# Three bf16 parts in place of two fp32r parts for the operands of a recurrence, and the engines that make them

## What was changed

`front` cuts each row of xn into three bf16 parts: ScalarE makes the first and the second, GpSimd subtracts for the rest and for the third. The low part of x, GpSimd's before, is VectorE's, and the copy of the statistics goes from VectorE to ScalarE. `projections` cuts B into three bf16 parts. `scan` drives with 48 bf16 rows (six pairs of parts for eight batches) in place of 32 fp32r rows, with each group's rows at the same partitions; the mask is bf16 and applied group by group, x_rows isn't cleared any more, and the loads of x come before the wait for the clearing.

```diff
-WINDOWS = (0, 1, 0)
-B_PARTS = (0, 0, 1)
-SPACING = 4
-KR = SPACING * GB
-ROWS = 4 * KR
+ORDER = (1, 0, 2)
+PAIRS = [(1, 0), (0, 0), (1, 1), (0, 1), (0, 2), (2, 0)]
+WINDOWS = (0, 0, 1)
+SPANS = [(0, 0, 16, 0), (1, 0, 16, 1), (2, 0, 8, 2), (2, 8, 8, 0)]
+KR = GB * len(PAIRS)
+ROWS = 64 + KR
...
-            def round_xn(n, quad, p, r):
+            def cut_first(n, quad, p, r):
                 act.wait_ge(s["xn_ready"], n + 1)
-                reached(act, parts_out[r % 2], 128 * quad + 64 * (r // 2))
-                nc.scalar.activation(high[:, r % 2], xn[:, r], ACT.Copy).then_inc(s["high_ready"], 1)
+                reached(act, parts_out[r], 96 * quad)
+                nc.scalar.activation(parts[:, r, 0], xn[:, r], ACT.Copy).then_inc(s["part1"], 1)
+
+            def cut_second(n, quad, p, r):
+                act.wait_ge(s["rest1"], n + 1)
+                nc.scalar.activation(parts[:, r, 1], rest[:, r % 2], ACT.Copy).then_inc(s["part2"], 1)
...
                 silu(q, par, 2 * b)
+                if lagged(q, par, b, 4):
+                    cut_second(*lagged(q, par, b, 4))
                 if lagged(q, par, b, 2):
                     scale(*lagged(q, par, b, 2))
                 if is_main(q):
                     tap0(q, 2 * b + 1)
                 if lagged(q, par, b, 3):
-                    round_xn(*lagged(q, par, b, 3))
+                    cut_first(*lagged(q, par, b, 3))
...
-            def split_xn(n, quad, p, r):
-
-                pool.wait_ge(s["high_ready"], n + 1)
-                nc.gpsimd.tensor_tensor(low[:, r % 2], xn[:, r], high[:, r % 2].bitcast(F32), ALU.subtract).then_inc(s["low_ready"], 1)
+            def cut_rest(n, quad, p, r):
+
+                pool.wait_ge(s["part1"], n + 1)
+                reached(pool, s["part3"], n - 1)
+                nc.gpsimd.tensor_tensor(rest[:, r % 2], xn[:, r], parts[:, r, 0], ALU.subtract).then_inc(s["rest1"], 1)
+
+            def cut_third(n, quad, p, r):
+
+                pool.wait_ge(s["part2"], n + 1)
+                nc.gpsimd.tensor_tensor(parts[:, r, 2], rest[:, r % 2], parts[:, r, 1], ALU.subtract).then_inc(s["part3"], 1)
...
             def slot(q, par, b, j):
+                if lagged(q, par, b, 4):
+                    cut_third(*lagged(q, par, b, 4))
                 if lagged(q, par, b, 2) and is_main(q):
                     n, quad, p, r = lagged(q, par, b, 2)
                     shifted(pool, nc.gpsimd, n, quad, r)
                 if lagged(q, par, b, 3):
-                    split_xn(*lagged(q, par, b, 3))
+                    cut_rest(*lagged(q, par, b, 3))
                 if lagged(q, par, b, 1):
                     root(*lagged(q, par, b, 1))
-                if b == 2 and not (isinstance(q, int) and q >= NQ - 1):
-                    split_x(q + 1, 1 - par)
...
-        x_rows = m.sb("x_rows", [ROWS, 2, TB * 512], F32R)
-        b_rows = m.sb("b_rows", [ROWS, 2, TB, P], F32R)
+        x_rows = m.sb("x_rows", [ROWS, 2, GP, TB * 512], BF16)
+        b_rows = m.sb("b_rows", [ROWS, 2, GP, TB, P], BF16)
+        mask = m.sb("mask", [ROWS, P], BF16)
...
-                op = nc.gpsimd.tensor_tensor(b_rows[:, par], b_rows[:, par].bitcast(F32), over(k["pick_mask"][:].unsqueeze(1), [ROWS, TB, P]), ALU.mult)
+                for g in range(GP):
+                    op = nc.gpsimd.tensor_tensor(b_rows[:, par, g], b_rows[:, par, g], over(mask[:].unsqueeze(1), [ROWS, TB, P]), ALU.mult)
                 op.then_inc(b_masked, 1)
...
                     for dh in range(2):
-                        rows = slice(64 * dh + KR * g, 64 * dh + KR * (g + 1))
-                        mm = pe.matmul(bx_ps[g][:, dh * 512:(dh + 1) * 512], b_rows[rows, par, t], x_rows[rows, par, t * 512:(t + 1) * 512],
+                        rows = slice(64 * dh, 64 * dh + KR)
+                        mm = pe.matmul(bx_ps[g][:, dh * 512:(dh + 1) * 512], b_rows[rows, par, g, t], x_rows[rows, par, g, t * 512:(t + 1) * 512],
                                        start=True, stop=True)
                     mm.then_inc(driven, 1)
...
-            nc.vector.memset(x_rows[:].bitcast(F32), 0.0).then_inc(cleared, 1)
-            nc.vector.memset(b_rows[:].bitcast(F32), 0.0).then_inc(cleared, 1)
+            nc.vector.memset(b_rows[32:64], 0.0).then_inc(cleared, 1)
+            nc.vector.tensor_copy(mask[:], k["pick_mask"][:]).then_inc(mask_ready, 1)
```

More of the change, by code:

```diff
@@ L173, in front @@
         xn = m.sb("xn", [P, 4, DI])
-        high, low = (m.sb(n, [P, 2, DI], F32R) for n in ("high", "low"))
+        parts = m.sb("parts", [P, 4, 3, DI], BF16)
+        rest = m.sb("rest", [P, 2, DI])
         rows = m.sb("rows", [P, 2, DI])
@@ L185, in front @@
         names = """consts xr_ready tap_ready conv_step conv_ready silu_ready nat_ready projT_ready projT_taken proj_ready proj_taken
-            mom_step mom_ready rs_ready centred scaled xn_ready high_ready low_ready sq_done taken zeroed x_rounded x_split""".split()
+            mom_step mom_ready rs_ready centred scaled xn_ready part1 rest1 part2 part3 sq_done taken zeroed x_rounded x_split""".split()
         s = {n: m.cleared_sem(n) for n in names}
-        x_loaded, emb_loaded, parts_out = ([m.cleared_sem(f"{n}{i}") for i in range(2)] for n in ("x_loaded", "emb_loaded", "parts_out"))
-        xn_out = [m.cleared_sem(f"xn_out{i}") for i in range(4)]
+        x_loaded, emb_loaded = ([m.cleared_sem(f"{n}{i}") for i in range(2)] for n in ("x_loaded", "emb_loaded"))
+        xn_out, parts_out = ([m.cleared_sem(f"{n}{i}") for i in range(4)] for n in ("xn_out", "parts_out"))
         block = ctx.enter_context(nc.Block())
@@ L240, in slot @@
                     n, quad, p, r = lagged(q, par, b, 4)
-                    sp.wait_ge(s["low_ready"], n + 1)
-                    for i, part in enumerate((high, low)):
+                    sp.wait_ge(s["part3"], n + 1)
+                    for i in range(3):
+                        row = 3 * GB * (j - 1) + GB * ORDER.index(i) + 4 * par + b
                         for h in range(2):
-                            sp.dma_start(d["xparts"][h, i, bass.ds(n, 1)].rearrange("o t c -> (o t) c"),
-                                         part[:, r % 2, h * 512:(h + 1) * 512].bitcast(F32)).then_inc(parts_out[r % 2], 16)
+                            sp.dma_start(d["xparts"][h, bass.ds(row, 1)].rearrange("o t c -> (o t) c"),
+                                         parts[:, r, i, h * 512:(h + 1) * 512]).then_inc(parts_out[r], 16)
             steps(sp, slot)
@@ L248, in _ @@
                 sp.wait_ge(xn_out[r], 16 * NQ)
-            for u in range(2):
-                sp.wait_ge(parts_out[u], 64 * NB // 2)
+                sp.wait_ge(parts_out[r], 96 * NQ)
         @block.tensor
@@ L309, in _ @@
             dv.wait_ge(s["zeroed"], 2)
-            dv.wait_ge(s["x_rounded"], 1)
-            nc.vector.tensor_tensor(x_low[:, 0], x_raw[:, 0], x_high[:, 0].bitcast(F32), ALU.subtract).then_inc(s["x_split"], 1)
             dv.wait_ge(s["consts"], 32)
@@ L338, in centre @@
                 reached(dv, xn_out[r], 16 * quad)
-                reached(dv, s["low_ready"], n - 3)
+                reached(dv, s["rest1"], n - 3)
                 reached(dv, s["sq_done"], n - 3)
@@ L342, in centre, with split_x @@
                                                op0=ALU.subtract, op1=ALU.mult).then_inc(s["centred"], 1)
+            def split_x(q, p):
+                dv.wait_ge(s["x_rounded"], q + 1)
+                nc.vector.tensor_tensor(x_low[:, p], x_raw[:, p], x_high[:, p].bitcast(F32), ALU.subtract).then_inc(s["x_split"], 1)
             def slot(q, par, b, j):
@@ L358, in slot @@
                     nc.vector.tensor_copy(k["proj"][:, bass.ds(older[0], 4)], proj_ps[:, 0:4 * NP].rearrange("p (b c) -> p b c", c=NP)).then_inc(s["proj_taken"], 1)
-                if b == 3 and older:
-                    dv.wait_ge(s["sq_done"], older[0] + 4)
-                    nc.vector.tensor_copy(k["stats"][:, bass.ds(older[0], 4)], stats[:, par]).then_inc(s["taken"], 1)
+                if b == 2 and not (isinstance(q, int) and q >= NQ - 1):
+                    split_x(q + 1, 1 - par)
+            split_x(0, 0)
             steps(dv, slot)
@@ L399, in take_projection, with keep_stats @@
                 nc.scalar.activation(projT[:], proj_ps[:], ACT.Copy).then_inc(s["projT_taken"], 1)
-            def round_xn(n, quad, p, r):
+            def cut_first(n, quad, p, r):
                 act.wait_ge(s["xn_ready"], n + 1)
-                reached(act, parts_out[r % 2], 128 * quad + 64 * (r // 2))
-                nc.scalar.activation(high[:, r % 2], xn[:, r], ACT.Copy).then_inc(s["high_ready"], 1)
+                reached(act, parts_out[r], 96 * quad)
[3 more added lines that the diff above has]
+                nc.scalar.activation(parts[:, r, 1], rest[:, r % 2], ACT.Copy).then_inc(s["part2"], 1)
+            def keep_stats(n, quad, p, r):
+                act.wait_ge(s["sq_done"], n + 4)
```

(62 more changed lines are left out.)

## The program it belongs to

```python
xr, gate = split(x @ W_in.T, 2); xr = xr + t_emb[:, None]
xc = silu(causal_conv4(xr, W_conv) + b_conv)               # 64 x 128 x 1024
xn = (xc - mean) / sqrt(var + 1e-5) * ln_g + ln_b
Bm, Cm, dt = split(xn @ W_xproj.T, 3)                      # 16 states each
dt = tanh(dt @ W_dt.T + b_dt) * 0.01
Ad = 1 + dt * -tanh(A_log);  Bd = Bm * min(norm(xn), 1)
h_t = clip(h_{t-1} * Ad_t + Bd_t (outer) xn_t, -10, 10)    # 64 x 16 x 1024
y_t = sum over states of C_t * h_t;  y = y + D * xn
x = x + (y * silu(gate)) @ W_out.T
x = x + attention(x, ...)
```

## Where the time went without the edit

| What | Value |
| --- | --- |
| Median of 3 runs | 3877.97 us (3877.88 to 3880.19) |
| The profiled execution: its own time, its span | 3882.89 us, 3881.2 us |
| TensorE (PE) busy, weight loads (PEld) | 3634.3 us (94%), 2288.9 us (59%) |
| VectorE (DVE) busy | 2887.8 us (74%) |
| ScalarE (ACT) busy | 1371.4 us (35%) |
| GpSimd (POOL) busy | 1439.2 us (37%) |
| 150 to 550 us, in `front` | PE 381.17, DVE 356.63, ACT 290.57, POOL 302.61 us of 400; granted clock 0.98 |
| 700 to 1900 us, in `scan` | PE 1182.97, DVE 1113.85, ACT 138.88, POOL 596.29 us of 1200; granted clock 0.99 |
| First drive of `scan` | at 712.98 us |

### Profiler output for the unedited kernel

One profiled execution on the slowest core, in us unless ns is written; L12 is line 12 of the kernel. 1 busy time (PEld: TensorE's weight loads), 2 busy tenths in 40 slices (PEclk: granted clock), 3 DMA queues, 4 the chain that ended last, 5 costly groups with the idle time before them and its releaser, 6 DMA issues. The chain is left out here.

```text
span 3881.2 us, 63700 instructions
## 1 busy us (share of the span) xinstructions
PE 3634.3 (94%) x21992; PEld 2288.9 (59%) x21992; DVE 2887.8 (74%) x3423; ACT 1371.4 (35%) x3591; POOL 1439.2 (37%) x1210
## 2 busy tenths in 40 slices
PE   7999984699999999999999799979999999999997
PEld 5777764233333333333333688867777777777776
DVE  6888886799999999999998655546565566555654
ACT  3777763011111111111111221115555555555554
POOL 1777764344454555445454400001221212221221
PEclk9999995799999999999999999989999999999999
DMA  3555555566666666666664776652332323233221
GB/s 107 219 209 222 216 197 200 138 173 173 184 175 179 169 175 178 169 180 169 176 183 131 286 245 237 248 171 88 91 95 85 104 87 103 84 97 90 95 74 55
DMA packets 264461, 606.90 MB, mean 156 GB/s; under 512 B 57072, under 2 KB 59760, under 8 KB 252528
## 3 DMA queue, kind: packets, MB, share of 16 engines
q1 hardware_dynamic: 211568, 504.09, 42.9%
q10 hardware_dynamic: 47616, 83.91, 6.2%
q0 software_dynamic: 5120, 16.78, 1.1%
HBM read 399.89 MB, written 204.73 MB: 156 GB/s over the span
## 5 line engine op out<-in xcount | busy, mean ns | idle before, releaser
L891 DVE CUSTOM_DVE_ANT_0 sc_state<-sc_state,sc_bx_ps,sc_kc 128x1024 f32<-128x1024 f32 x1016 | 1316.5, 1338 | 81.2 <-PE sc_bx_ps L820 55.6
L820 PEld LDWEIGHTS sc_bx_ps<-sc_x_rows,sc_b_rows 32*128 32x128 f32 x2048 | 189.2, 182 | 653.6 <-DVE sc_state L891 374.4
L820 PE MATMUL sc_bx_ps<-sc_x_rows,sc_b_rows 32*128 32x512 f32 x2048 | 512.5, 496 | 38.7 <-POOL sc_b_rows L782 38.1
L848 PE MATMUL sc_y_ps<-sc_state,sc_c_cols 128*32 128x512 f32 x4088 | 545.3, 605 | 1.4 <-POOL sc_c_cols L790 1.4
L923 ACT ACTIVATE sc_gate<-sc_gate_ps 128x512 f32<-128x512 f32 x128 | 76.5, 598 | 957.1 <-issue 710.0
L1523 ACT ACTIVATE at_probs<-at_scores,at_less 128x128 f32<-128x128 f32 x1024 | 362.2, 402 | 83.2 <-DVE at_less L1634 83.2
L319 DVE SCALAR_TENSOR_TENSOR fr_conv<-fr_xr_ps,conv_w,fr_conv 128x508 f32<-128x508 f32 (+2 forms) x384 | 282.3, 742 | 55.5 <-ACT fr_conv L370 46.5
L1267 POOL TENSOR_TENSOR scales<-scales,at_x 128x512 f32<-128x512 f32 x64 | 81.2, 1269 | 501.1 <-DVE scales L1654 501.1
L1523 ACT ACTIVATION_READ_ACCUMULATOR at_probs<-at_scores,at_less 128x1 f32 x1024 | 248.0, 242 | 0.0
L1258 POOL TENSOR_TENSOR at_norm<-at_var,powers 128x1 f32<-128x1 f32 x64 | 41.5, 648 | 552.5 <-DVE at_var L1606 552.2
L782 POOL TENSOR_TENSOR sc_b_rows<-sc_b_rows,pick_mask 128x1024 fp32r<-128x1024 f32 x64 | 152.5, 2383 | 248.3 <-DMA sc_b_rows<-bparts 248.3
(11 more groups left out here) (267 smaller groups left out, 7368.4 us busy)
## 6 DMA issues: line engine op xcount, KB each, us to landing
sc_x_rows<-xparts SPq DMA_DIRECT2D x384, 256.0 KB, 5.3
xn<-fr_xn SPq DMA_DIRECT2D x64, 512.0 KB, 2.6
xparts<-fr_high SPq DMA_DIRECT2D x128, 256.0 KB, 2.2
xparts<-fr_low SPq DMA_DIRECT2D x128, 256.0 KB, 2.5
sc_dx<-xn SPq DMA_DIRECT2D x256, 128.0 KB, 6.0
gate<-sc_gate ACTq DMA_DIRECT2D x128, 256.0 KB, 3.3
y<-sc_y ACTq DMA_DIRECT2D x256, 128.0 KB, 2.5
me_y<-y SPq DMA_DIRECT2D x32, 1024.0 KB, 9.3
```

Of the source, the lines that this page charges most:

```text
L820: mm = pe.matmul(bx_ps[g][:, dh * 512:(dh + 1) * 512], b_rows[rows, par, t], x_rows[rows, par, t * 512:(t + 1) * 512], start=True, stop=True)
L848: mm = pe.matmul(y_ps[t // 4][rows, :], c_cols[:, at_par, g, t], state[:, t % 2, g, dh * 512:(dh + 1) * 512], start=t % 4 == 0, stop=t % 4 ...
L891: op = nc.vector._custom_dve(bass.dve_ops.TENSOR_ADD_SAT, out=state[:, t % 2, g], in0=over(zero[:], [P, DI]) if n % NTB == 0 and t == 0 el ...
```

## Timing with the edit

Change in run time: -2.3%.

| What | Before | After |
| --- | --- | --- |
| Median of 4 runs | 3877.93 us | 3788.57 us (3787.58 to 3790.83) |
| Ratio to before, 95% interval | | 0.9769 [0.9753, 0.9786] |
| The profiled execution's span | 3881.2 us | 3787.4 us |
| Start to the first instruction of `projections` on VectorE | 620.4 us | 641.1 us |
| From there to the first drive | 92.6 us | 85.5 us |

The change is faster by 89 us. By the traces, the recurrence gave 107.1 us and the step into it 7.1 us; the first stage took 20.7 us back; `merge` and `attention` didn't move. The sum, with 0.3 us for the rest, is -93.8 us, the difference of the two spans; the execution profiled before took 3882.89 us, 5 more than the median.

A forecast was written before the change was run, and what follows sets the result against it. It took TensorE's order to bound the recurrence, VectorE after the change, and GpSimd with ScalarE the first stage. The terms -60 - 5 + 10 + 3 = -52 gave 3828 us, 8 times in 10 between 3785 and 3890.

The forecast's parts named there:

- What set the pace of the recurrence: In the recurrence, TensorE's order of work, 2.74 us a position, sets the pace, with VectorE's two updates close behind at 2.59.
- What the change takes from TensorE: In the recurrence, only the drive's weight load shortens, 0.09 us twice per position; its matmul streams 512 columns as before.
- The gain of the recurrence: TensorE's 2.74 us falls to about 2.56, under VectorE's 2.59: at most 0.15 x 512 = 77 us, 60 booked.
- The step into the recurrence: 5 us gained at the recurrence's start, from the 6.88 us memset less some 2.4 for the mask; 3 lost in projections.
- The first stage: A row, 8.43 us before, becomes limited by GpSimd and ScalarE at about 8.5 us; 10 us lost booked.
- The ring: In the first stage, three GpSimd operations at 2.4 us plus 1.05 on ScalarE, about 8.5 with handovers, limit each row.
- The wait that the change takes away: In the first stage, TensorE's wait for the low part of x, 1.6 us a quad, goes but can't be used.

## Looking back

### Why the prediction was right in direction and short in size

The kernel got faster by 89 us, where 50 had been forecast (its terms add up to 52). The main cause is the bf16 type of the drives (the matmuls that make the outer product of the recurrence): their weights load in 92 ns where the fp32r load took 181. TensorE's order for a position of the recurrence fell from 2.74 to 2.54 us, and the stage from 1413.1 to 1306.0 us. The forecast had both the gain of the recurrence and the loss of the first stage too small. That 3788.57 us lies within the stated range, 3.6 us above its lower end, is luck: with the first stage's loss as small as forecast, the kernel would have come out below the range.

- **What set the pace of the recurrence: right.** The forecast said that TensorE's sum of work for a position did, with VectorE close behind. With one gate matmul of three left out of the kernel before, drives untouched, the stage took 1306.8 us and the kernel 3773.67 us.
- **What the change takes from TensorE: right.** The forecast took only the weight load, 0.09 us twice a position. Measured is 0.10 us of a drive's hold, of which the load is 0.09. With both operands read as fp32r, in the same rows and from the same bytes, the stage took 1415.3 us again and the kernel 3896.35 us. The Trainium skill, page "TensorE: Matmul & The Clock Gate", section "Weight-path perf modes — Fast Weight Load (FWL) and DoubleRow", says that weights of 128 columns in a type other than fp32 are loaded the fast way, and gives about a factor of two; this trace agrees if fp32r is counted as fp32, 184 ns for fp32r against 92 for bf16 with 48 rows. The same page of the Trainium skill, section "LDWEIGHTS (loading the stationary operand)", says that rows don't count, only columns; 181 ns for 32 rows and 184 for 48 agree.
- **The gain of the recurrence: the term that was mis-sized.** Booked were 60 us of at most 77; it gave 107. The forecast cut TensorE's saving off at VectorE's floor, taken as busy time over count: 1.296 us an update, 2.59 a position. Updates that follow without a wait overlap: 30 of them took 37.70 us, 1.257 each, so the floor is 2.51 us. The old busy time held the whole last update of every run that a wait had cut. TensorE's saving therefore counts in full: a drive holds it 0.32 us instead of 0.42, twice a position, 0.20 x 512 = 102 us, an estimate. With 2.54 and 2.51 us the two engines are now close together. With TensorE's order at 2.51 us (the gate matmul left out, fp32r drives) the stage was no shorter, which speaks for VectorE; which of them sets the pace there wasn't tried.
- **The step into the recurrence: right side, larger.** Five us gained at its start and 3 lost in the projections, 2 in sum, had been booked; 7.1 were gained between the start of the projections and the first drive. The 3 us did not show: VectorE got to its first operation of the recurrence 65.3 us after the start of the projections, where it had been 67.6.
- **The first stage: the step that failed.** The forecast made a ring the limit, in which GpSimd, with three large operations a row, and ScalarE wait for each other, and booked 10 us lost. The stage lost 20.7 us: 4.0 ahead of the first centring of a row on VectorE, 12.0 from there to the last, and 4.7 behind it. The ring shows only in the last 4.7: without GpSimd's operation for the third part, first to last centring took 540.2 us, no less than the 537.2 with it, the stretch behind fell from 23.2 to 19.1 us, and the kernel took 3788.30 us. The forecast had left out VectorE's new work, 2.28 us a quad for the low part of x, in place of a copy of 1.32 us (17.2/13) that left it. The new operation stands ahead of the taps of two chunks in VectorE's order, so TensorE runs out of free PSUM tiles and waits 2.2 us, and behind 6 of 11 such waits the granted clock fell (0.72 over 6.2 us in one). For the first quad it also stands behind a wait for the rows of the layer norm and started at 32.76 us instead of 29.40, which is most of the 4.0. Without that work the kernel took 3752.53 us, 36 us less, with a granted clock of 1.00 and 507.2 us from first to last centring; the ring turned a row in 8.05 us, so its 8.5 us had also been put too high. One reason is that GpSimd's subtractions with a bf16 operand took 2.15 us there, where 2.4 had been carried over from fp32r.
- **The wait that the change takes away: wrong.** TensorE's 1.6 us a quad for the low part of x was said to go without use. It went and came back as the wait of 2.2 us for the convolution: the same work moved from an engine that was late to one that stands in the way. The 0.64 us more a quad (24.3/11 against 18.8/12) are some 10 us over sixteen quads, an estimate, of the 12.0 between the centrings. With neither wait those took 507.2 us against 525.2 in the kernel before, so the time could be used; the copy had left VectorE there too.

The run without VectorE's work left out TensorE's wait for the low part too, also for the first quad; how the 36 us divide between the wait, the clock, GpSimd's longer subtraction and the first quad wasn't measured by itself. Putting the low part of x at another place in VectorE's order wasn't tried.

### What to carry to other kernels

Where matmuls on few rows alternate with others, look at how long each holds the engine until the next weight load: 0.10 us less of it, twice in each of 512 positions, was by this estimate worth nearly all of the 107 us here. Read an engine's floor from an unbroken run in the timeline and not from busy time over count, when waits cut it. Work that is moved to an engine with spare time in the mean (VectorE was busy 357 of 400 us) still costs what it holds up: look at what stands behind it in that engine's order, and at the clock of the engine that then waits.

### What the hardware showed that was not expected

- VectorE's updates of 128x1024 overlap when they follow each other: each lasts 1340 ns, and 30 in a run took 37.70 us.
- GpSimd's subtraction of 128x1024 took 2.15 us with one operand bf16 and an fp32 or bf16 result, 2.40 with an fp32r operand and result. The one with the bf16 result took 3.28 us where VectorE's subtraction of 128x2048 ran beside it; with VectorE's left out it took 2.16 at most.
- A wait of 2.2 us on TensorE was followed by a granted clock of 0.72 over 6.2 us; four products took up to 1.91 us instead of 1.08. Behind 6 of 11 such waits the clock was 0.72 to 0.76 and behind 5 it stayed at 1.00; in the kernel before it fell behind 4 of 12 waits of 1.6 us.
